# Fetching one gathered tile in 96 by 128 plain row transfers, and two edge loads in one

**Trace summary.** The page is one execution under the profiler, slowest core; times in us unless marked ns, Lnnn a source line. Parts: engine busy times, 40 slices in busy tenths (PEclk is TensorE's granted clock), DMA queues, the critical chain, the costliest instruction groups (busy, mean ns, idle before and its releaser), DMA issues.

```text
span 2108.4 us, 51954 instructions
## 1 busy us (share of the span) xinstructions
PE 1835.3 (87%) x18510; PEld 1018.7 (48%) x18510; DVE 1486.4 (70%) x3613; ACT 524.8 (25%) x1006; POOL 1511.3 (72%) x1598
## 2 busy tenths in 40 slices
PE   5798888888888888888889999999999999989964
PEld 5354444444444444444445555555555555545543
DVE  4477666666666666666667777777777777777758
ACT  2122222222222222222222222222222222222225
POOL 2777777777777777777777777777777777777712
PEclk8699999999999999999999999999999999999985
DMA  8344344444444434444344434444444444344403
GB/s 300 108 117 113 114 113 113 113 114 113 114 113 114 113 113 113 114 113 113 113 115 114 114 113 114 113 113 114 113 113 113 113 115 113 113 113 114 112 21 125
DMA packets 156591, 244.46 MB, mean 116 GB/s; under 512 B 85280, under 2 KB 98208, under 8 KB 156544
## 3 DMA queue, kind: packets, MB, share of 16 engines
q0 software_dynamic: 75024, 204.97, 33.8%
q1 hardware_dynamic: 74912, 32.36, 5.8%
q10 hardware_dynamic: 6608, 6.55, 0.9%
HBM read 230.64 MB, written 13.11 MB: 116 GB/s over the span
## 4 chain that ended last, share of the span: by engine, by line
POOL 65%; issue 24%; PE 4%; DVE 3%; ACT 1%; POOLq 1%; DMA 1%; SPq 0%; DVEq 0%; ACTq 0%
POOL near_X L477 65%; PE near_tpw_ps L516 1%; DMA near_X<-up_rows,idx 1%; PE near_hid_ps L498 1%; PE near_hid_ps L493 1%; PE near_sum_ps L540 1%; DVE fin_z L1467 1%; PE near_hid_ps L503 0%; DVE near_prod L671 0%; PE near_sum_ps L537 0%; DVE fin_bn L1479 0%; DVE fin_z L1465 0%; POOLq L92 0%; DVE fin_mv L1485 0%; PE near_sum_ps L551 0%
## 5 line engine op out<-in xcount | busy, mean ns | idle before, releaser
L477 POOL DMA_INDIRECT near_X<-up_rows,idx x1563 | 1481.0, 948 | 517.8 <-issue 513.3
L671 DVE TENSOR_TENSOR near_prod<-near_tpw_ps,near_X 128x384 f32<-128x384 f32 x1564 | 789.1, 545 | 0.0
L667 DVE TENSOR_TENSOR near_prod<-near_tpw_ps,near_X 128x256 f32<-128x256 f32 x782 | 324.3, 415 | 523.6 <-DMA near_X<-up_rows,idx 488.9
L604 ACT ACTIVATE near_hid<-near_hid_ps 128x512 f32<-128x512 f32 x588 | 351.3, 597 | 1083.7 <-PE near_hid_ps L503 565.3
L516 PE MATMUL near_tpw_ps<-table,near_hid 64*128 64x256 f32 x3136 | 451.7, 407 | 0.0
L537 PE MATMUL near_sum_ps<-near_prod,near_hot 128*24 128x256 f32 x3130 | 251.3, 392 | 193.5 <-DVE sums L681 193.5
L516 PEld LDWEIGHTS near_tpw_ps<-table,near_hid 64*128 64x128 f32 x3136 | 274.1, 189 | 196.1 <-issue 148.1
L540 PE MATMUL near_sum_ps<-near_prod,near_hot 128*24 128x128 f32 x9378 | 339.3, 277 | 0.0
L540 PEld LDWEIGHTS near_sum_ps<-near_prod,near_hot 128*24 128x24 f32 x9378 | 278.7, 105 | 70.0 <-issue 3.1
L537 PEld LDWEIGHTS near_sum_ps<-near_prod,near_hot 128*24 128x24 f32 x3130 | 60.6, 101 | 412.3 <-issue 400.8
L493 PE MATMUL near_hid_ps<-rbf,table 32*128 32x512 f32 x392 | 222.4, 647 | 14.6 <-issue 13.8
(11 more groups left out here) (128 smaller groups left out, 691.0 us busy)
## 6 DMA issues: line engine op xcount, KB each, us to landing
near_X<-up_rows,idx POOLq DMA_INDIRECT x1563
rbf<-rbf_in_dram SPq DMA_DIRECT2D x196, 64.0 KB
x<-x_cm_dram SPq DMA_DIRECT2D x12, 512.0 KB, 13.7
up_rows<-up_sb ACTq DMA_DIRECT2D x12, 512.0 KB, 3.8
out_dram<-fin_y SPq DMA_DIRECT2D x12, 512.0 KB, 2.9
idx<-src_idx_dram SPq DMA_DIRECT2D x196, 4.0 KB
sh<-sh_in_dram SPq DMA_DIRECT2D x196, 16.0 KB
table<-table_dram SPq DMA_DIRECT2D x1, 998.0 KB, 9.2
```

The lines of the kernel that those rows point to most:

```text
L477: pool.indirect_dma_start(out=X[u][:, t, :], out_offset=None, in_=up_dram[:, :], in_offset=bass.IndirectOffsetOnAxis(ap=idx[u][:, t:t + 1] ...
L604: nc.scalar.activation(out[:, :], hid_ps[:, :], ACT.Silu).then_inc((act1, act2, act3)[layer], 1)
L667: nc.vector.tensor_tensor(prod[u % 2][:, t, 0::7, :], tpw_ps[b][:, 0:n, 0::3, :], X[u][:, t, 0:C].unsqueeze(2).to_broadcast([P, n, 2, C]), ...
L671: done = nc.vector.tensor_tensor(prod[u % 2][:, t, 1 + 3 * v:4 + 3 * v, :], tpw_ps[b][:, 0:n, 1 + v:2 + v, :].to_broadcast([P, n, 3, C]), ...
```

**Starting point.**

| what | before |
|---|---|
| median of three runs | 2104.28 us |
| the profiled execution's own time | 2110.75 us |
| its span | 2108.4 us |
| TensorE busy | 1835.3 us (87%) |
| VectorE busy | 1486.4 us (70%) |
| ScalarE busy | 524.8 us (25%) |
| POOL busy | 1511.3 us (72%), 1,598 instructions |
| chain that ended last | POOL 65%, issue 24%, TensorE 4%, VectorE 3% |

**Reference program.**

```python
up0 = h0 @ W_up0
up1 = jnp.einsum('ncx,cd->ndx', h1, W_up1)
r = silu(edge_rbf @ M1); r = silu(r @ M2); r = silu(r @ M3)
tpw = (r @ M4).reshape(-1, 4, C)
x0, x1 = up0[snd], up1[snd]                      # the gather of source rows
sh0, sh1 = edge_sh[:, 0], edge_sh[:, 1:]         # harmonics of each edge
m0e = tpw[:, 0] * x0 * sh0[:, None] + tpw[:, 3] * einsum('ecx,ex->ec', x1, sh1) * inv3
m1e = tpw[:, 1][:, :, None] * x0[:, :, None] * sh1[:, None, :] + tpw[:, 2][:, :, None] * x1 * sh0[:, None, None]
msg0 = jax.ops.segment_sum(m0e, rcv, num_segments=n)
msg1 = jax.ops.segment_sum(m1e, rcv, num_segments=n)
# then per node: linear layers, a polynomial, normalization over the nodes, residual and layer norm
```

**Change tried.** Three rounds make a turn of twelve groups (96 tiles). In the first 16 turns the last tile of the turn's last group is no longer gathered by POOL. SP reads its 128 indices from a one-partition tile into registers and issues 128 plain DMAs, each of one row of 1 KB into one partition of a spare ninth tile of buffer X3. They are dealt out in ten bundles of 12 or 13 rows, one behind the edge loads of each of ten successive groups. Indices and harmonics of a group come in one transfer where there were two, so SP issues two edge loads per group. The loops of every engine now hold twelve groups instead of four. To make room, a buffer of the node stage (`b`) is laid over `hid`.

```diff
+TURN = 3
+BUNDLES = SLOTS * TURN - 2
...
+        self.hand_tiles = self.rounds // TURN
...
+def bundle(q):
+    return q * P // BUNDLES, (q + 1) * P // BUNDLES
...
 def run_steps(engine, step, sz, extra):
...
+    first, final = sz.node_from // TURN, (sz.rounds - 1) // TURN
...
+    def looped(begin, end, nodes):
+        with engine.Fori(begin, end) as m:
+            for r in range(TURN):
+                i = TURN * m + r
+                for u in range(SLOTS):
+                    step(i, u, i - sz.node_from if nodes else None, m, r)
+
+    unrolled(0)
+    looped(1, first, False)
+    unrolled(first)
+    looped(first + 1, final, True)
+    unrolled(final)
...
-            sp.dma_start(idx[u][:, :], src_idx[bass.ds(g * P, P), :]).then_inc(loaded[u], 16)
+            sp.dma_start(edges[u][:, :], edges_in[bass.ds(g * P, P), :]).then_inc(loaded[u], 16)
             sp.dma_start(rbf[u], rbf_in[bass.ds(g * 32, 32), :]).then_inc(loaded[u], 16)
-            sp.dma_start(sh[u][:, :, :].rearrange("p t k -> p (t k)"),
-                         sh_in[bass.ds(g * P, P), :]).then_inc(loaded[u], 16)
...
+        X = [sb(f"X{s}", [P, TG + (s == SLOTS - 1), F]) for s in range(SLOTS)]
+        hand_idx = sb("hand_idx", [1, P], I32)
...
+        def in_hand(u, m, r):
+            return r == TURN - 1 and u == SLOTS - 1 and not (isinstance(m, int) and m >= sz.hand_tiles)
 
         @block.sync
         def _(sp):
-            def step(i, u, k):
+            def step(i, u, k, m, r):
                 g = SLOTS * i + u
...
+                if not (isinstance(g, int) and g < SLOTS):
+                    at_least(sp, prod_done, BANKS * (g - SLOTS + 1))
+                    clear(sp, loads_cleared)
+                    load_edges(sp, g, u)
+                phase = SLOTS * r + u
+                if phase == 2 and not (isinstance(m, int) and m >= sz.hand_tiles):
+                    sp.dma_start(hand_idx[:, :], hand_in[bass.ds(m, 1), :]).then_inc(hand_idx_in, 16)
+                if phase >= SLOTS - 1 and not (isinstance(m, int) and m >= sz.hand_tiles):
+                    fetch_rows(m, phase - SLOTS + 1)
+                if phase == 0 and not (isinstance(m, int) and m < 1):
+                    fetch_rows(m - 1, BUNDLES - 1)
+
+            def fetch_rows(n, q):
+                if q == 0:
+                    sp.wait_ge(hand_idx_in, 16 * (n + 1))
+                    clear(sp, fetches_cleared)
+                begin, end = bundle(q)
+                _loads, rows = nc.values_load_multi_w_load_instructions(
+                    hand_idx[0:1, begin:end], engines=(mybir.EngineType.SP,), min_val=0, max_val=sz.rows - 1,
...
+                for p, row in zip(range(begin, end), rows):
+                    sp.dma_start(X[SLOTS - 1][p:p + 1, TG, :],
+                                 up_dram[bass.ds(row, 1), :]).then_inc(by_hand[q % 2], 16)
...
         def _(pool):
...
-                for t in range(full(g)):
+                for t in range(full(g) - in_hand(u, m, r)):
                     pool.indirect_dma_start(
...
             def products(g, i, u, m, r, b):
...
+                if b == BANKS - 1 and in_hand(u, m, r):
+                    from_t = slice(TG - 2, TG + 1, 2)
+                    for s in range(2):
+                        dve.wait_ge(by_hand[s], 16 * hand_rows[s] * (m + 1))
...
-        self.b = [sb(f"b{s}", [P, J, P]) for s in range(2)]
+        self.b = [sb("b0", [P, J, P])]
```

More of the change, by code:

```diff
@@ L97, in clear, with unrolled @@
     engine.sem_inc(passed, 1)
+def bundle(q):
+    return q * P // BUNDLES, (q + 1) * P // BUNDLES
 def run_steps(engine, step, sz, extra):
[L103 to L115, removed]
+    first, final = sz.node_from // TURN, (sz.rounds - 1) // TURN
+    def unrolled(m):
+        for i in range(TURN * m, min(TURN * m + TURN, sz.rounds)):
+            for u in range(SLOTS):
+                step(i, u, i - sz.node_from if i >= sz.node_from else None, m, i % TURN)
+    def looped(begin, end, nodes):
+        with engine.Fori(begin, end) as m:
+            for r in range(TURN):
+                i = TURN * m + r
+                for u in range(SLOTS):
+                    step(i, u, i - sz.node_from if nodes else None, m, r)
[4 more added lines that the diff above has]
+    unrolled(final)
     for g in range(sz.groups, sz.groups + extra):
-        step(g // SLOTS, g % SLOTS, None)
+        i = g // SLOTS
+        step(i, g % SLOTS, None, i // TURN, i % TURN)
 def run_groups(engine, step, groups, extra):
@@ L146, in slot_of, with build @@
     return i + (u + ahead) // SLOTS, (u + ahead) % SLOTS
-def build(nc, x_cm, src_idx, dst_pt, dst_rows, first_dst, sh_in, rbf_in, w_up_dram, table_dram, out, sz):
+def build(nc, x_cm, edges_in, hand_in, dst_pt, dst_rows, first_dst, rbf_in, w_up_dram, table_dram, out, sz):
     G = sz.groups
@@ L182, in build @@
         misfit = keep("misfit", [1, 1], I32)
-        idx = [keep(f"idx{s}", [P, TG], I32) for s in range(SLOTS)]
-        sh = [keep(f"sh{s}", [P, TG, 4]) for s in range(SLOTS)]
+        edges = [keep(f"edges{s}", [P, 5 * TG]) for s in range(SLOTS)]
+        idx = [edges[s][:, 0:TG].bitcast(I32) for s in range(SLOTS)]
+        sh = [edges[s][:, TG:5 * TG].rearrange("p (t k) -> p t k", t=TG) for s in range(SLOTS)]
         rbf_slots = keep("rbf", [P, 4 * P])
@@ L392, in build @@
             collect(nc, block, path, sz, sums_dram, identity, sums, node)
-            edges_near(nc, block, path, sz, up_dram, load_edges, idx, sh, rbf, loaded, parts, lane_row, rel, strip_at,
+            edges_near(nc, block, path, sz, up_dram, hand_in, load_edges, idx, sh, rbf, loaded, parts, lane_row, rel, strip_at,
                        base_i, sums, node)
@@ L396, in build, with edges_near @@
             finish(nc, block, sz, x, sums, out, identity, fold_halves, parts, eps_col, node)
-def edges_near(nc, block, path, sz, up_dram, load_edges, idx, sh, rbf, loaded, parts, lane_row, rel, strip_at, base_i,
+def edges_near(nc, block, path, sz, up_dram, hand_in, load_edges, idx, sh, rbf, loaded, parts, lane_row, rel, strip_at, base_i,
                sums, node):
@@ L421, in sem @@
             return ctx.enter_context(nc.semaphore("near_" + name))
-        X = [sb(f"X{s}", [P, TG, F]) for s in range(SLOTS)]
+        X = [sb(f"X{s}", [P, TG + (s == SLOTS - 1), F]) for s in range(SLOTS)]
+        hand_idx = sb("hand_idx", [1, P], I32)
         hid = sb("hid", [P, 4 * P])
+        node.b.append(hid[:, :].rearrange("p (j n) -> p j n", j=J))
         hid3 = [sb(f"hid3_{s}", [P, 4 * P]) for s in range(2)]
@@ L451, in edges_near @@
         shift_done, shifted, added = sem("shift_done"), sem("shifted"), sem("added")
-        gathers_cleared = sem("gathers_cleared")
-        n_in = 3
+        gathers_cleared, loads_cleared, fetches_cleared = (
+            sem(f"{name}_cleared") for name in ("gathers", "loads", "fetches"))
+        hand_idx_in, by_hand = sem("hand_idx_in"), [sem(f"by_hand{s}") for s in range(2)]
+        n_in = 2
+        hand_rows = [sum(bundle(q)[1] - bundle(q)[0] for q in range(s, BUNDLES, 2)) for s in range(2)]
@@ L456, in _ @@
+        def in_hand(u, m, r):
+            return r == TURN - 1 and u == SLOTS - 1 and not (isinstance(m, int) and m >= sz.hand_tiles)
         @block.sync
         def _(sp):
-            def step(i, u, k):
+            def step(i, u, k, m, r):
                 g = SLOTS * i + u
[L460 to L463, removed]
+                if not (isinstance(g, int) and g < SLOTS):
[16 more added lines that the diff above has]
+                    hand_idx[0:1, begin:end], engines=(mybir.EngineType.SP,), min_val=0, max_val=sz.rows - 1,
+                    skip_runtime_bounds_check_because="sources are rows of x, as for the gathers")
+                for p, row in zip(range(begin, end), rows):
+                    sp.dma_start(X[SLOTS - 1][p:p + 1, TG, :],
+                                 up_dram[bass.ds(row, 1), :]).then_inc(by_hand[q % 2], 16)
@@ L656, in make_shift, with products @@
                                         ALU.is_equal).then_inc(shift_done, 1)
-            def products(g, i, u, b):
+            def products(g, i, u, m, r, b):
                 n = tiles_of(g, b)
@@ L661, in products @@
                     return
-                t = slice(first_tile(b), first_tile(b) + n)
+                t = from_t = slice(first_tile(b), first_tile(b) + n)
                 if b == 0:
-                    dve.wait_ge(gathered[u], 16 * (TG * i + full(g)))
+                    turn = TG * TURN - (u == SLOTS - 1)
+                    dve.wait_ge(gathered[u], 16 * (turn * m + TG * r + full(g) - in_hand(u, m, r)))
                     at_least(dve, summed, g - 1)
+                if b == BANKS - 1 and in_hand(u, m, r):
+                    from_t = slice(TG - 2, TG + 1, 2)
+                    for s in range(2):
+                        dve.wait_ge(by_hand[s], 16 * hand_rows[s] * (m + 1))
                 dve.wait_ge(mm4, BANKS * g + b + 1)
```

(14 more changed lines are left out.)

**After the run.** New time over old: 0.9907, so faster.

The changed kernel takes 2085.69 us (median of 4 runs, 2084.74 to 2086.59) against 2104.27 us of the kernel before (4 runs, 2103.87 to 2105.52): 18.6 us less. The ratio on record is 0.9907, with a 95% interval of 0.9895 to 0.9918, or 17 to 22 us. The profiled execution took 2086.36 us, close to its median. That of before took 2110.75 us, 6.5 us above its own, so the two spans (2084.6 and 2108.4 us) are not subtracted here.

What follows compares the result with a forecast made beforehand. POOL's own issuing was taken to bound the whole edge stage: 2104.3 us less 20.0 us for 16 gathers gives 2084.3, plus 1 us for longer unrolled code, predicted as 2085 us, with a range of 2079 to 2103 us.

Steps and rivals of the forecast that it cites:

- POOL's issuing sets the time: Edge stage: each gather costs POOL 1.253 us (0.948 busy, 0.305 issue), so 16 fewer gathers save 20.0 us.
- The merged load takes nothing off the path: Edge loads on SP: merging them saves nothing on the path that sets the end, but frees SP 0.52 us per group.
- 1 us for the longer code: Longer unrolled code: 1 us added to the sum of 2084.3 us.
- The others have room: Edge stage: POOL waited 2.4 us in 1800 for products, VectorE 2.6 us per group for gathers; others can follow.
- The bundles delay the edge loads: SP's queue: a bundle may delay the next group's loads a few us, but they are issued two groups ahead.
- SP's work fits into a turn: SP, turn of 12 groups: loads 12.6, indices 0.5, rows 67.2 us, 80.3 of some 119; 38.7 left for index loads.
- No row shows what an index load takes: SP's loads of an index into a register: 0.30 us each may be taken for 128; clearly less expected, coming in bundles.
- strongest way to the other side: SP: index loads of 0.35 us make a turn 125.1 us, adding 78 us, about 2182; slower by over 0.2%: chance 0.16.
- its formula: SP's turn: edge loads 12.6 us, index transfer 0.5 us, plus 128 times a 0.525 us row issue and one index load.

**Why the prediction was right in its time, and where a step was wrong.**

The main cause of the outcome is the number of gathers that POOL issues. With the merged load and the loops of twelve but all eight gathers the kernel took 2106.10 us, as before (2106.18). With seven gathers in every twelfth group and no rows, so that the messages of 16 tiles are left out, it took 2086.05 us: 20.05 us for 16 gathers, all of the gain.

- POOL's issuing sets the time, so 16 gathers of 1.253 us are worth 20.0 us: right. The runs gave 20.05 us, and the change itself 18.6 us, with 20.0 inside its interval. That the forecast of 2085 came within 0.7 us of 2085.69 is partly luck: the four runs of the change alone spread over 1.9 us, and the 1 us that was added for the longer code has no counterpart.
- The merged load takes nothing off the path: not contradicted, ratio 1.0001 (0.9991 to 1.0011) with it and the longer loops together; neither was tried alone.
- 1 us for the longer code: not there. TensorE did lose 1.4 to 3.6 us at the end of each of twelve passes of a loop, and after ten of them its granted clock was 0.50 to 0.72 over the next 6 us. But VectorE's wait for gathers shrank in return (with all eight gathers and no rows, from 473.4 to 350.7 us between 200 and 2000 us), and the time did not move. The Trainium skill, "Runtime: NRT & Kernel Launch", Instruction fetch mechanics, says that a taken branch to code outside the current window of two pages waits until that code is fetched, and that TensorE's instruction memory holds 2048 instructions, in blocks of 256. The traces agree if the whole memory is the window: 18,510 matmuls and as many weight loads over 196 groups are 189 a group, so by an estimate from that page twelve groups (2,267) are over its figure and four (756) under, and only the loop of twelve shows the waits. They do not agree if the window is two blocks, as the loop of four would be over 512 too. The DMA queues for instructions moved 271 packets with the loops of twelve where they had moved 47. That fetching is the waits' cause was not tried.
- The others have room: right, but the room shrank. VectorE's wait for gathers from 200 to 2000 us fell from 473.4 to 289.2 us, and its wait for TensorE rose from 2.4 to 120.9 us.
- The bundles delay the edge loads, but those are issued two groups ahead of POOL: right. They still came at least 16.7 us ahead of the group's first gather (20.1 before; groups 11 to 189), an edge load was POOL's last releaser only 7 times, for 0.3 us at most, and VectorE never waited for a row in that stretch.
- SP's work fits into a turn: right, by other prices. Rows follow each other by 0.41 us where the prediction took 0.525 from the spacing of the edge loads, and the ten index loads of a turn take 21.5 us where 38.7 were free. With all that goes with them, rows and index loads take 79.3 us of a turn, where 106 were allowed (67.2 for rows and 38.7 for loads).
- No row shows what an index load takes, but it is clearly less than 0.30 us, as the loads come in bundles and one need not wait for another: this step was wrong in its first half, and only the bundles carried the second. The trace of before has such rows, for the one value that SP reads ahead of the edge stage, and for a value that VectorE's queue reads in each of 196 groups:

```profile
L78 SPq TENSOR_LOAD <-misfit x1: 462/462/462, 52.4 to 52.4; - x1
L677 DVEq TENSOR_LOAD <-base_i x196: 299/306/329, 94.7 to 2025.1; - x196
```

At SP's price 128 loads would be 59 us, more than the 38.7 that were free, and the forecast would have been slower; at VectorE's they would be 39 us, just as much as was free. With the indices read one by one, each ahead of its row, the kernel did become slower: 0.497 us a load, 2494.28 us, SP on 72% of the chain. The change escapes because one instruction reads 12 or 13 indices in 0.92 to 2.89 us, at most 0.22 us each. So the price of an index was guessed rightly for the bundles, and without them the same count of loads puts the time far outside the range. Whether single loads overlap when they follow each other was not tried: in that run a row's issue lay between every two.

As the strongest way to the other side the prediction named dearer index loads that make SP set the pace, and that was the right one. By its formula a load of 0.497 us gives 12.6 + 0.5 + 128 x (0.525 + 0.497) = 143.9 us a turn, and 145.4 were measured; but two errors meet there. A row and its load took 0.97 us in the median where the formula has 1.02, and what is left of the turn for the edge loads and the rest is some 22 us (145.4 - 128 x 0.965) where it has 13.1.

**What to carry to other kernels.**

Where one engine's issuing sets the pace, count its instructions: here each of the 16 that moved to an engine with free time was worth its whole period, 1.25 us. That holds until the other queue is full: a tile took 79.3 us of SP's time, and 26.6 us of a turn were left, so by an estimate from these two a second tile in each turn would not fit. Price the receiving queue by every instruction that it gets, register loads too, and look for rows of the same operation anywhere in the trace. Before taking more away, read the waits of the engine behind the bottleneck: they show how much room is left before another engine sets the pace.

**What the runs showed of the hardware.**

- A load of one register on SP took 0.426 to 0.707 us (median 0.497). One instruction that fills 12 or 13 took 0.92 to 1.19 us when it began at index 0, 12, 64 or 76, and 2.85 to 2.89 us at the six other places, in all 16 turns. The Trainium skill, "Runtime: NRT & Kernel Launch", Instruction fetch mechanics, gives some 200 ns for each register even in bulk, for loads from HBM. The six longer bundles agree (2.87 / 13 = 0.22 us), from on-chip memory; the four shorter ones (0.08 to 0.09 us) and the single loads do not.
- The 2048 extra row transfers left POOL's gathers alone: with eight gathers one took 946 ns in the median with and without them, and the time moved by 0.3 us.
- After a wait of 1.4 to 3.6 us at the end of a loop of twelve groups TensorE's granted clock fell from 1.00 to between 0.50 and 0.72 over the next 6 us in ten of twelve cases; in the other two, after 1.79 and 1.44 us, it stayed at 1.00.
